# Attention with 8 channels a head in units of half a batch element, with one exponential instruction a unit

**Trace summary.** One profiled execution on the slowest core, in us unless ns is written; L12 is line 12 of the kernel. 1 busy time (PEld: TensorE's weight loads), 2 busy tenths in 40 slices (PEclk: granted clock), 3 DMA queues, 4 the chain that ended last, 5 costly groups with the idle time before them and its releaser, 6 DMA issues. The chain is left out here.

```text
span 6042.5 us, 121907 instructions
## 1 busy us (share of the span) xinstructions
PE 5222.6 (86%) x33010; PEld 3505.6 (58%) x33010; DVE 3023.5 (50%) x7605; ACT 3757.2 (62%) x14586; POOL 2387.5 (40%) x2617
## 2 busy tenths in 40 slices
PE   8788888887899999877787776888878887999999
PEld 4465666665566666445555553444445555777777
DVE  5455555554333333555565564656556555333333
ACT  1366666665687787236666665888867886444444
POOL 0366666665222222023443443777755554000000
PEclk9999999998999999997777777999989998999999
DMA  5511111110100000561111110000000001000000
GB/s 178 178 46 47 43 47 47 45 44 28 30 19 17 14 19 14 171 187 51 54 58 51 54 55 15 19 17 19 16 27 22 25 22 50 7 10 9 9 10 7
DMA packets 245875, 269.07 MB, mean 45 GB/s; under 512 B 46336, under 2 KB 210368, under 8 KB 245440
## 3 DMA queue, kind: packets, MB, share of 16 engines
q1 hardware_dynamic: 225216, 258.78, 14.1%
q10 hardware_dynamic: 20480, 8.40, 0.5%
HBM read 160.15 MB, written 106.97 MB: 44 GB/s over the span
## 5 line engine op out<-in xcount | busy, mean ns | idle before, releaser
L448 POOL TENSOR_TENSOR att_pr<-att_ex,att_rc 128x308 f32<-128x308 f32 (+1 forms) x1280 | 1077.7, 842 | 1859.5 <-DVE att_rc L929 1847.5
L711 PE MATMUL att_psS<-att_k_bd,att_qT 128*128 128x154 f32 (+2 forms) x3584 | 1064.4, 406 | 215.1 <-ACT att_ex L549 146.2
L549 ACT ACTIVATE att_ex<-att_psS,att_mx 128x77 f32<-128x77 f32 (+1 forms) x3072 | 1013.3, 365 | 296.6 <-DVE att_mx L923 295.6
L549 ACT ACTIVATE att_ex<-att_sc,att_mx 128x77 f32<-128x77 f32 x2048 | 709.3, 351 | 419.2 <-DVE att_mx L923 417.3
L722 PE MATMUL att_psT<-att_ident,att_pr 128*77 128x128 f32 (+1 forms) x5120 | 823.6, 286 | 149.6 <-POOL att_pr L448 149.4
L722 PEld LDWEIGHTS att_psT<-att_ident,att_pr 128*77 128x77 f32 (+1 forms) x5120 | 673.0, 155 | 450.6 <-POOL att_pr L448 192.6
L557 ACT ACTIVATE att_pT<-att_psT 77x512 f32<-77x512 f32 (+1 forms) x1280 | 775.6, 606 | 202.6 <-PE att_psT L722 198.7
L711 PEld LDWEIGHTS att_psS<-att_k_bd,att_qT 128*128 128x128 f32 x3584 | 571.8, 203 | 382.1 <-ACT att_ex L549 178.8
L753 PE MATMUL att_psA<-att_wo,att_oT 128*128 128x128 f32 x3584 | 770.7, 322 | 0.0
L921 DVE TENSOR_REDUCE att_mx<-att_psS 128x4 f32<-128x308 f32 (+1 forms) x768 | 421.3, 549 | 619.3 <-PE att_psS L711 556.6
L549 ACT ACTIVATION_READ_ACCUMULATOR att_ex<-att_psS,att_mx 128x1 f32 x3072 | 709.8, 232 | 0.0
(11 more groups left out here) (178 smaller groups left out, 7359.4 us busy)
## 6 DMA issues: line engine op xcount, KB each, us to landing
shifted_scores<-pos_stage SPq DMA_DIRECT2D x256, 312.0 KB, 4.1
att_p_sb<-shifted_scores SPq DMA_DIRECT2D x128, 623.5 KB, 3.9
att_x_raw<-x SPq DMA_DIRECT2D x64, 256.0 KB, 2.9
att_x_res<-x SPq DMA_DIRECT2D x64, 256.0 KB, 2.8
x<-att_h SPq DMA_DIRECT2D x48, 256.0 KB, 2.7
x<-att_x_new SPq DMA_DIRECT2D x32, 256.0 KB, 2.4
att_kvT<-in_ctxT SPq DMA_DIRECT2D x48, 154.0 KB
pos_xi<-in_x ACTq DMA_DIRECT2D x128, 32.0 KB, 3.7
```

Of the source, the lines that this page charges most:

```text
L448: nc.gpsimd.tensor_tensor(pr[:, i % NB, :].rearrange("p (h k) -> p h k", h=G), ex[:, i % NB, :].rearrange("p (h k) -> p h k", h=G), over(r ...
L549: ins = nc.scalar.activation(ex[:, i % NB, hs], psS[i % 2][:, hs] if pos is None else sc[:, i % NB, hs], ACT.Exp, bias=mx[:, i % NB, c:c + ...
L711: mm = pe.matmul(psS[i % 2][:, j * W:(j + 1) * W], qT[:, m, b * P:(b + 1) * P], k_bd[:, m, b, :] if big else k_bd[:, b % 2, G * g:G * (g + ...
```

**Old kernel.**

- time, median of 3 (range): 6044.76 us (6040.11 to 6047.27)
- span of the profiled execution: 6042.5 us
- busy: TensorE matmul, ScalarE, VectorE, GpSimd: 86%, 62%, 50%, 40%

**Task.**

```python
# att2
content = jnp.einsum('bqhe,bkhe->bhqk', q_head + r_w_bias, k_head)
pos_shift = jnp.take_along_axis(pos, rel_idx[None, None], axis=3)
attn = jax.nn.softmax((content + pos_shift) * scale, axis=-1)
ctx = jnp.einsum('bhqk,bkhe->bqhe', attn, v_head)
attn_out = jnp.einsum('bqhe,hed->bqd', ctx, w_o)
h = _layer_norm(q + attn_out, ln1_g, ln1_b)
u = jax.nn.gelu(h @ ffn_w1 + ffn_b1)
return _layer_norm(h + u @ ffn_w2 + ffn_b2, ln2_g, ln2_b)
# att3 and att4, after a layer norm of the queries (and of the context)
scores = jnp.einsum('bhqd,bhkd->bhqk', q, k) / jnp.sqrt(jnp.float32(dh))
out = jnp.einsum('bhqk,bhkd->bhqd', jax.nn.softmax(scores, axis=-1), v)
x = x + out.transpose(0, 2, 1, 3).reshape(q_in.shape[0], q_in.shape[1], D) @ out_w.T + out_b
```

**Change tried.** The three layers go from `attention_phase` to a new `narrow_phase`. A unit is now half a batch element, 8 heads, so that a turn has 8 steps. The differences:

- The scores come from two products over 32 rows each. ScalarE, not GpSimd, spreads the keys.
- VectorE (GpSimd in att2) subtracts the maxima from the scores. One exponential then covers all 8 heads, and VectorE sums it in an instruction of its own.
- The transposed probabilities of a unit take a single PSUM tile of two banks, copied in one go.
- The head products of 4 slots are summed in PSUM into a dense tile, so that a batch element has one output product instead of four, each with a residual addition of its own.
- All other products (projections, feed-forward, transposes of inputs) share one PSUM bank in a fixed order of uses.
- In each step ScalarE takes the newest exponential first, then the copy of the transposed probabilities of three units before.

```diff
--- before.py
+++ after.py
+def narrow_phase(nc, name, turns, x_in, x_out, w, *, keys, ctxT=None, ctx=None, pos=None, pre=False, post=None,
+                 scale=1.0):
...
+    UN = 2 * QUAD
+    HN = H // 2
+    GK = G * keys
+    T_LAG, O_LAG, EX = 3, 4, 4
...
+    v_sb = sb("v_sb", [keys, 2, G, 520])
...
+    sc = sb("sc", [P, 2, HN * keys])
+    ex = sb("ex", [P, EX, HN * keys])
+    mx = sb("mx", [P, 2, HN])
+    sm = sb("sm", [P, 2, HN])
+    rc = sb("rc", [P, 2, HN])
+    pT = sb("pT", [keys, 2, HN * P])
+    oT = sb("oT", [P, 2, P])
...
+    wide = lambda n: ph.stack.enter_context(nc.psum_tensor(f"{name}_{n}", [P, 1024], F32))
+    psS = [wide("psS0"), wide("psS1")]
+    psT = wide("psT")
+    psO, psM = ph.psum("psO"), ph.psum("psM")
...
+    uses = [("wo1", res_added, -1, 2)]
+    if post:
+        uses.append(("hid0", ffn1_out, -2, 1))
+    uses.append(("v", v_copied, 0, 1))
+    if post:
+        uses.append(("hid1", ffn1_out, -2, 2))
+    uses.append(("wo2", res_added, -1, 3))
+    if post:
+        uses.append(("hid2", ffn1_out, -2, 3))
+    if ctx is not None:
+        uses.append(("cT", c_copied, 1, 1))
+    if post:
+        uses.append(("hid3", ffn1_out, -2, 4))
+    uses += [("wo3", res_added, -1, 4), ("xT", x_copied, 1, 1)]
+    if post:
+        uses.append(("out", z_made, -2, 1))
+    uses += [("wo0", res_added, 0, 1), ("k", k_copied, 1, 1), ("q", q_copied, 1, 1)]
+    if post:
+        uses.append(("yT", y_copied, -1, 1))
+    order = [u[0] for u in uses]
+    def bank_free(eng, T, use):
+        i = order.index(use)
+        for n in range(1, 2 * len(uses)):
+            _, signal, d, k = uses[(i - n) % len(uses)]
+            d -= 1 if i - n < 0 else 0
+            if i - n >= -len(uses) and T.has(d):
+                wait(eng, signal, T, d, k)
+                return
...
+            def lower(T, u):
+                if T.has(0) and pos is not None:
+                    sv = sc[:, u % 2, :].rearrange("p (h k) -> p h k", h=HN)
+                    wait(pool, found, T, 0, u + 1)
+                    nc.gpsimd.tensor_tensor(sv, sv, over(mx[:, u % 2, :], 2, keys), ALU.subtract).then_inc(lowered.sem, 1)
+            def normalise(T, d, u):
+                if T.has(d):
+                    ev = ex[:, u % EX, :].rearrange("p (h k) -> p h k", h=HN)
+                    wait(pool, summed, T, d, u + 1)
+                    nc.gpsimd.tensor_tensor(ev, ev, over(rc[:, u % 2, :], 2, keys), ALU.mult).then_inc(probs.sem, 1)
...
+            def exponential(T, u):
+                if T.has(0):
+                    wait(act, lowered, T, 0, u + 1)
+                    wait(act, p_turned, T, 0, u + 1 - EX)
+                    nc.scalar.activation(ex[:, u % EX, :], sc[:, u % 2, :], ACT.Exp, scale=scale).then_inc(exped.sem, 1)
+            def copy_probs(T, d, u):
+                if T.has(d):
+                    wait(act, p_turned, T, d, u + 1)
+                    wait(act, headed, T, d, u - 1)
+                    nc.scalar.activation(pT[:, u % 2, :], psT[0:keys, :], ACT.Copy).then_inc(p_copied.sem, 1)
+            def copy_heads(T, d, u):
+                if T.has(d) and u % 2:
+                    b = u // 2
+                    wait(act, headed, T, d, u + 1)
+                    wait(act, woed, T, d, b - 1)
+                    nc.scalar.activation(oT[:, b % 2, :], psO[:, 0:P], ACT.Copy).then_inc(o_copied.sem, 1)
...
+            def spread_k(T, d):
+                if T.has(d):
+                    wait(act, ked, T, d, 1)
+                    wait(act, scored, T, d - 1, 0)
+                    for c in range(G):
+                        ins = nc.scalar.activation(k_bd[:, T.par(d), :, c, :], psM[:, 0:GK].rearrange("p (b k) -> p b k", b=QUAD),
+                                                   ACT.Identity, bias=bk_own[:, c:c + 1] if bk is not None else 0.0,
+                                                   scale=own[:, c:c + 1])
+                    ins.then_inc(k_copied.sem, 1)
...
+            def body(T):
+                for j in range(UN):
+                    exponential(T, j)
+                    copy_probs(T, *back(j, T_LAG))
+                    if j == 3:
+                        copy_ctx(T, 1)
+                    if j == 5:
+                        copy_x(T, 1)
+                    if j == 7:
+                        copy_q(T, 1)
+                    copy_heads(T, *back(j, O_LAG))
+                    if post and j < FF:
+                        bias_hidden(T, -2, j)
+                    if post and j == FF - 1:
+                        activate(T, -2)
+                    if j == 6:
+                        spread_k(T, 1)
+                    if post and j == 7:
+                        copy_y(T, -1)
...
+            def scores(T, u):
+                if T.has(0):
+                    b, p = u // 2, T.par(0)
+                    if u == 0:
+                        wait(pe, q_copied, T, 0, 1)
+                        wait(pe, k_copied, T, 0, 1)
+                    wait(pe, left, T, 0, u - 1)
+                    pe.sem_inc(apart_p, 1)
+                    for i in range(2):
+                        g = 2 * (u % 2) + i
+                        mm = pe.matmul(psS[u % 2][:, 512 * i:512 * i + GK], qT[32 * g:32 * g + 32, p, b * P:(b + 1) * P],
+                                       k_bd[32 * g:32 * g + 32, p, b, :, :], start=True, stop=True)
+                    mm.then_inc(scored.sem, 1)
+            def turn_probs(T, d, u):
+                if T.has(d):
+                    wait(pe, probs, T, d, u + 1)
+                    wait(pe, p_copied, T, d, u)
+                    for n in range(HN):
+                        mm = pe.transpose(psT[0:keys, n * P:(n + 1) * P], ex[:, u % EX, n * keys:(n + 1) * keys], ident[:])
+                    mm.then_inc(p_turned.sem, 1)
+            def heads(T, d, u):
+                if T.has(d):
+                    b, p = u // 2, T.par(d)
+                    if u == 0:
+                        wait(pe, v_copied, T, d, 1)
+                    if u % 2 == 0:
+                        wait(pe, o_copied, T, d, b)
+                    wait(pe, p_copied, T, d, u + 1)
+                    for n in range(HN):
+                        g, c = 2 * (u % 2) + n // G, n % G
+                        at = 512 * g + 32 * (4 * c + b)
+                        mm = pe.matmul(psO[32 * c:32 * c + 32, 0:P], v_sb[:, p, :, :].rearrange("k g x -> k (g x)")[:, at:at + 32],
+                                       pT[:, u % 2, n * P:(n + 1) * P], start=(g == 0), stop=(g == G - 1))
+                    mm.then_inc(headed.sem, 1)
+            def out_product(T, d, b):
+                if T.has(d):
+                    wait(pe, o_copied, T, d, b + 1)
+                    bank_free(pe, T, f"wo{b}")
+                    pe.matmul(psM[:, 0:P], oT[:, b % 2, :], wo[:], start=True, stop=True).then_inc(woed.sem, 1)
...
+            def body(T):
+                for j in range(UN):
+                    scores(T, j)
+                    turn_probs(T, *back(j, T_LAG))
+                    if j == 0:
+                        out_product(T, -1, 1)
+                    if j == 1:
+                        values(T, 0)
+                    if j == 2:
+                        out_product(T, -1, 2)
+                    if j == 3:
+                        turn_ctx(T, 1)
+                    if j == 4:
+                        out_product(T, -1, 3)
+                    if j == 5:
+                        turn_x(T, 1)
+                    if j == 6:
+                        out_product(T, 0, 0)
+                    if j == 7:
+                        queries(T, 1)
+                    heads(T, *back(j, O_LAG))
+                    if post and j < FF:
+                        hidden(T, -2, j)
+                    if post and j == 5:
+                        ff_out(T, -2)
+                    if j == 6:
+                        the_keys(T, 1)
+                    if post and j == 7:
+                        turn_y(T, -1)
...
+            def largest(T, u):
+                if T.has(0):
+                    b, s = u // 2, u % 2
+                    S = psS[s][:].rearrange("p (i x) -> p i x", i=2)[:, :, 0:GK].rearrange("p i (c k) -> p i c k", c=G)
+                    m = mx[:, s, :].rearrange("p (i c) -> p i c", i=2)
+                    wait(dve, scored, T, 0, u + 1)
+                    if pos is None:
+                        v.reduce_max(m, S, AX_X).then_inc(found.sem, 1)
+                    else:
+                        pv = p_sb[:, b, :].rearrange("p (n j) -> p n j", n=H)[:, HN * s:HN * (s + 1), 0:S2].rearrange(
+                            "p (i c) k -> p i c k", i=2)
+                        wait(dve, exped, T, 0, u - 1)
+                        wait(dve, pos_in[b], T, 0, 16)
+                        v.tensor_tensor(sc[:, s, :].rearrange("p (i c k) -> p i c k", i=2, c=G), S, pv, ALU.add
+                                        ).then_inc(added.sem, 1)
+            def subtract(T, u):
+                if T.has(0):
```

(85 more changed lines are left out.)

433 lines of the change are left out of this document (added).

**Outcome.** New time over old: 0.972, so faster.

The changed kernel took 5879.04 us (5865.27 to 5887.41) beside 6043.12 us before: a ratio of 0.972, 95% interval 0.971 to 0.974, so 164 us less. The forecast was 374 us less.

What follows compares the result with a forecast made beforehand. The round trip was to bound the kernel, at 48, 42 and 34.5 us a turn in att2, att3 and att4. Over 16 turns 272 us less (some 30 to filling and draining), 27 and 102: 5670 us, range 5470 to 5870.

Steps and rivals of the forecast that it cites:

- a round trip of two steps in each layer: Scores through head products set the pace; att4: VectorE 2.4 us, exponential 0.75, copy 1.0, TensorE 3.5, together 7.7.
- filling and draining att2: Some 30 us of the 272 us forecast to be saved in att2 go to this.
- Passes of 0.8 and 1.2 us on VectorE: One VectorE pass over a unit, estimated at 0.8 us for 616 elements and 1.2 us for 1024.
- three of four: Share of exponential starts the change was said to remove, with all accumulator reads and 12 of 16 output products a turn.
- the term for the shared bank: Added to the round trip of 7.7 us for two steps in att4, giving 34.5 us a turn.
- The slower end that was named: Single transposed tile and shared bank make every step wait, clock falls: about 6175 us with the filling; chance of slower 0.09.

**Why the prediction was right in its direction and wrong in its size.**

**What was forecast.** 374 us less, from a round trip of two steps in each layer (scores, maximum, sum, subtraction, exponential, copy, transposes, head products), plus a few us a turn for the shared PSUM bank, through which the next turn is prepared, and 30 us for filling and draining att2. Measured: 164 us less, 5879.04 instead of 6043.12 us. att2 took 172 us less and att4 47 less. att3 took 54 us more, where 27 less was forecast, so in that layer the direction was wrong as well.

**The main cause of the measured outcome.** The gain lies in att2 above all. It comes mostly from the larger units and what goes with them, not from the single exponential: with eight exponentials a unit again, and so without VectorE's sum pass, the kernel took 5938 us, so 105 us or more of the 164 were kept, and the single exponential was worth 59. Which part of the larger units it is (half as many steps, fewer output products, GpSimd freed from spreading keys) was not separated. The gain is small, and att3 lost, because a step now passes through a long chain of waits. In the kernel before, ScalarE was 81% busy in att3 with the per-head exponentials; after, it waits for VectorE half of the time (324 of 600 us), and three passes of VectorE of 1.21 us each stand in every step. Three things lengthen this chain, each shown by a run that removes it. Without the maximum and the subtraction in att3 and att4 the kernel took 390 us less, with nothing prepared for later turns in these layers 227 less, and with ScalarE's copy ahead of its exponential 143 less. The price of the subtraction alone, which the change added, was not measured.

**Right: the durations, and the kind of limit.** Passes of 0.8 and 1.2 us on VectorE were forecast and measured (0.79 and 1.21). The forecast said that the round trip would set the pace, and the runs just named, each of which shortens it, bear that out. The trip's size was nearly right too. With nothing prepared for later turns, att4 took 28.6 us a turn, 7.15 for two steps beside 7.7 forecast. For att3 the forecast gave only the whole turn, 42 us; with the same term for the bank as in att4 that leaves 9.6 for two steps, and 10.25 were measured. That the two errors of the trip nearly cancel, att4 shorter and att3 longer, is luck. One reading of the change was wrong without harm: it removes seven of eight exponential starts (64 a turn become 8), not three of four.

**Wrong: the term for the shared bank.** The forecast put preparing the next turn through this bank at 3.7 us a turn in att4 (34.5 less four trips of 7.7). Leaving that work out took 8.8 us a turn from att4 (37.4 to 28.6) and 6.1 from att3 (47.1 to 41.0). The products themselves are short. The cost is that TensorE, working in order, waits in the middle of a turn for norms on GpSimd and for the bank and the queries to be read out, about 5 us a turn in att3, and the next scores come behind. In att4 the bank's 5.1 us too little, less 2.2 that the trip was put too long, make the 2.9 us a turn that the layer missed. In att3 2.4 from the bank and 2.7 from the trip make 5.1. In 16 turns that is 46 and 82 us, beside 55 and 81 us missed. att2 took 52.5 us a turn instead of 48 and missed 70 us. ScalarE's order has a part in that (the layer took 36 us less with the copy first); how much its feed-forward makes stays open.

**Overlooked: the trip need not be that long.** The forecast's sum listed the exponential and the copy one behind the other without asking in which order ScalarE takes them. ScalarE takes the exponential, which waits for VectorE, ahead of a copy whose data are ready. The single transposed tile stays taken meanwhile, and TensorE waits with the next transposes and, behind them, the next scores. With the copy first and nothing else changed the kernel took 5736 us, 143 us less. With the copy first and nothing prepared for later turns in att3 and att4 it took 5353, 526 less, where the two alone gave 143 and 227. Two limits stood side by side, and each hid a large part of what the other cost.

**The slower end that was named came about in part.** The forecast gave a chance of 0.09 to a slower time, if the single transposed tile and the single bank made every step wait and the clock fell with TensorE's waits: 8 us a step in att2, 6 in att3, 5.5 in att4. The measured steps are 6.6, 5.9 and 4.7 us, and the granted clock fell from 0.98 to 0.78 in att3. So att3 ended where this case put it, and the other two layers did not.

**The clock: not settled in full.** The granted clock fell from 0.98 to 0.78 in att3 and from 0.93 to 0.82 in att4, which could itself have cost the time. With products that nobody reads put where TensorE waits, it rose to 0.86 in both, and the two layers took 22 us less, while att2, which had no such product, took 14 less in the same execution. The clock went to 0.93 and 0.89 without any such product when the maximum and the subtraction were left out. That fits a fall that follows from the waits. What it adds to them was small for the rise that was reached; at a full clock it was not measured.

**What to carry to other kernels.**

When an engine is relieved, ask which engine gets the work and whether that engine's pass lies between one unit's scores and the next: a pass on a round trip lengthens every step, whatever the engine's busy share. On an engine that works in order, put the instruction whose data are ready first and the one that waits last, above all when the ready one frees a tile that has a single buffer. Work for the next turn belongs where its inputs have long been there, since TensorE works in order and one late norm holds back the next scores and every engine behind them.

**What the hardware showed that was not expected.**

- Two products over 32 rows each, in different row groups, took hardly longer than one over 128 rows: 1.13 us for the two products of 512 columns in the timeline of the kernel after (four records from 3982.65 us), 1.02 us for one in the kernel before, both at a granted clock of 1.00. Ends of matmuls are modelled, but VectorE's maximum also starts 1.18 us after these scores do, at 3983.83, and 1.06 us after those of the kernel before. The lines of the kernel after and of the kernel before:

```profile
3982.65 1.13 PE L1471 MATMUL att_psS<-att_k_bd,att_qT 32*128 32x512 f32 x4
```

```profile
3972.35 1.02 PE L711 MATMUL att_psS<-att_k_bd,att_qT 128*128 128x512 f32 x2
```

The Trainium skill, "TensorEngine Tiling (Array Packing)", section Key Properties, says that different tiles can execute matmuls in parallel, and this trace agrees with that: one after the other at the rate of the kernel before, the two would take about 2 us. No run has one product over 32 rows alone.

- In att3 TensorE falls to the lower of its two levels (1.2 and 2.4 GHz) within a turn and comes back in the next. In the kernel with the copy first, the granted clock in att3 is 1.00 from 3820 to 3840 us and 0.50 from 3840 to 3863. Shortly before the fall TensorE had waited 2.06 us, for a copy of head outputs; at the lower level it waited another 5.08 us, for a norm. The clock is 1.00 again from 3864 us, after TensorE had worked without a wait since 3855.66. At the lower level scores took 2.08 us and eight transposes 1.97, beside 1.13 and 1.09 later, and VectorE had been idle for 5.5 us when its maximum started. The Trainium skill, "TensorE: Matmul & The Clock Gate", section Part 1, calls the slow level the default that activity releases, and this trace agrees: the clock rose in a stretch of work without a wait. From that kernel's timeline:

```profile
3847.59 1.11 PE L1528 MATMUL att_psM<-att_ident,att_x_nrm 128*128 128x128 f32 x4 [5.08 <-POOL att_x_nrm L1332]
...
3849.64 2.08 PE L1471 MATMUL att_psS<-att_k_bd,att_qT 32*128 32x512 f32 x4
...
3851.65 1.97 PE L1480 MATMUL att_psT<-att_ident,att_ex 128*128 128x128 f32 x8
3851.77 1.23 DVE L1625 TENSOR_REDUCE att_mx<-att_psS 128x8 f32<-128x1024 f32 x1 [5.50 <-PE att_psS L1471]
```

- ScalarE's exponential follows the columns: 717 ns for 616 and 1057 ns for 1024, by the difference 0.83 ns a column. The Trainium skill, "ScalarE: Activation LUTs", section What ACT_TABLE_LOAD costs, gives 186 ns plus 0.833 ns a column for immediate scale and bias, 699 and 1039 ns, and the measurements lie 18 ns above.
